# Residual rows made in the causal stage, and another order of VectorE's work in the cosine projection

**Profile.** One profiled execution on the slowest core, in us unless ns is written; L12 is line 12 of the kernel. 1 busy time (PEld: TensorE's weight loads), 2 busy tenths in 40 slices (PEclk: granted clock), 3 DMA queues, 4 the chain that ended last, 5 costly groups with the idle time before them and its releaser, 6 DMA issues. The chain is left out here.

```text
span 2334.7 us, 58035 instructions
## 1 busy us (share of the span) xinstructions
PE 1692.6 (72%) x18220; PEld 1098.5 (47%) x18220; DVE 1594.4 (68%) x3058; ACT 1323.7 (57%) x2431; POOL 790.7 (34%) x1492
## 2 busy tenths in 40 slices
PE   3669999985554788888651697464799999751997
PEld 2424444444433455555451586232344444351886
DVE  7769999978966677777541132897799999652332
ACT  3658888882332676676510243476688888720443
POOL 4411111113444555555447254122111111055344
PEclk9779999998966899999955799787799999955999
DMA  5643333321224222222112565334332232142441
GB/s 164 211 95 106 112 102 111 105 77 48 68 93 140 71 77 81 78 77 80 33 53 102 184 228 177 104 126 127 82 81 80 81 80 78 32 138 86 125 119 53
DMA packets 254089, 237.29 MB, mean 102 GB/s; under 512 B 82307, under 2 KB 221663, under 8 KB 253968
## 3 DMA queue, kind: packets, MB, share of 16 engines
q1 hardware_dynamic: 242640, 210.73, 31.4%
q0 software_dynamic: 11328, 25.04, 3.1%
HBM read 142.13 MB, written 94.73 MB: 101 GB/s over the span
## 5 line engine op out<-in xcount | busy, mean ns | idle before, releaser
L1018 DVE TENSOR_REDUCE plain_neg<-plain_max 128x4 f32<-128x1024 f32 x512 | 607.3, 1219 | 91.0 <-PE plain_max L808 88.6
L1135 ACT ACTIVATE plain_prob<-plain_exp 128x1024 f32<-128x1024 f32 x512 | 510.0, 1022 | 55.8 <-PE plain_exp L897 49.6
L1018 DVE TENSOR_REDUCE causal_neg<-causal_max 128x6 f32<-128x768 f32 x256 | 238.8, 954 | 96.3 <-PE causal_max L815 95.0
L910 PE MATMUL plain_exp<-plain_prob,plain_vst 128*9 128x256 f32 x4096 | 271.6, 383 | 30.6 <-ACT plain_prob L1135 30.3
L1090 POOL TENSOR_TENSOR plain_msp<-plain_neg,plain_nil 128x16 bf16<-128x16 f32 x128 | 28.2, 220 | 679.7 <-DVE plain_neg L1018 679.7
L808 PE MATMUL plain_max<-kept_kst,kept_qst 48*128 48x256 bf16 x2048 | 193.6, 279 | 88.9 <-DVE plain_neg L1018 49.2
L1135 ACT ACTIVATE causal_prob<-causal_exp 128x768 f32<-128x768 f32 x256 | 196.9, 809 | 69.3 <-PE causal_exp L897 67.1
L897 PE MATMUL plain_exp<-kept_qst,kept_kst 50*128 50x256 bf16 x2048 | 200.8, 274 | 5.6 <-DMA kept_qst<-plain_mrow 4.2
L1099 POOL TENSOR_SCALAR_AFFINE_SELECT causal_prob<-causal_prob 128x512 f32<-128x512 f32 x256 | 162.3, 634 | 0.0
L910 PEld LDWEIGHTS plain_exp<-plain_prob,plain_vst 128*9 128x9 f32 x4096 | 87.5, 90 | 145.2 <-ACT plain_prob L1135 64.4
L808 PEld LDWEIGHTS plain_max<-kept_kst,kept_qst 48*128 48x128 bf16 x2048 | 77.3, 95 | 147.8 <-DVE plain_neg L1018 76.8
(11 more groups left out here) (306 smaller groups left out, 3708.5 us busy)
## 6 DMA issues: line engine op xcount, KB each, us to landing
kept_qst<-qk_stacks SPq DMA_DIRECT2D x192, 96.0 KB
kept_kst<-qk_stacks SPq DMA_DIRECT2D x192, 96.0 KB
e_wx<-w_experts SPq DMA_DIRECT2D x35, 514.5 KB
qk_stacks<-plain_parts SPq DMA_DIRECT2D x32, 384.0 KB, 2.6
kept_qst<-qk_stacks SPq DMA_DIRECT2D x192, 64.0 KB
kept_kst<-qk_stacks SPq DMA_DIRECT2D x192, 64.0 KB
qk_stacks<-cosine_parts SPq DMA_DIRECT2D x32, 384.0 KB, 2.6
slots<-plain_empty SPq DMA_DIRECT2D x16, 645.0 KB, 3.3
```

The lines of the kernel that those rows point to most:

```text
L910: i = nc.tensor.matmul(place[32 * g:32 * g + VW, q0:T], vst[:, k, kt, h, :], prob[:, h // 2, h % 2, T * kt:T * kt + T - q0], start=kt == 0 ...
L1018: nc.vector.tensor_reduce(neg[:, k % 2, :, :, p].rearrange("p t x -> p x t"), scores, AX.X, ALU.max, negate=True).then_inc(s_read, 1)
L1135: nc.scalar.activation(prob[:, p, :, 0:SW], exp_ring[EXP_AT[p]][:, :, 0:SW], ACT.Exp, scale=SCALE)\
```

**Old kernel.**

| what | value |
|---|---|
| time, median of 3 (lowest to highest) | 2339.08 us (2338.49 to 2341.52) |
| profiled execution, its time / its span | 2336.71 us / 2334.7 us |
| busy: PE, DVE, ACT, POOL | 72%, 68%, 57%, 34% |
| 535.5 to 641 us, queries projection: DVE, PE, ACT, POOL busy | 97.01, 59.26, 35.69, 45.80 us of 105.5 |
| 748 to 1161 us, causal attention: DVE, PE, ACT, POOL busy | 297.15, 331.92, 273.95, 221.89 us of 413 |
| 1470 to 1625 us, cosine projection: DVE, PE, ACT, POOL busy | 136.27, 92.28, 109.85, 38.09 us of 155 |

**Computes.**

```python
x = x + _L0_attn_ref(_layernorm(x), ...)
x = x + _L0_ffn_ref(_layernorm(x), ...)      # its residual is the layer-normed input y
x = x + _L1_attn_ref(_layernorm(x), ...)
x = x + _L1_ffn_ref(_layernorm(x), ...)

def _L0_ffn_ref(y, ...):
    y = y + mla_attention(rmsnorm(y, norm1_w), Wq, Wdkv, Wuk, Wuv, Wo, ln_g, ln_b)   # causal
    y = y + moe(rmsnorm(y, norm2_w), ...)
    return y

def _L1_attn_ref(x, ...):
    q, k, v = split(x @ Wqkv)                 # 16 heads of 8
    q = rms_norm(q, q_scale); k = rms_norm(k, k_scale)
    attn = softmax(q @ k.T * 8 ** -0.5)
    return (attn @ v).reshape(...) @ Wproj + bproj
```

**Change tried.** The queries projection wrote the layer-normed row to `m.y` and multiplied it by `rr` in a second pass. Now `rr` is multiplied by `rstd` once, one pass makes the projection's operand straight from `m.x`, and the causal attention writes the row of `m.y` itself, one row per unit between its third and fourth maximum. Apart from that, in `cosine` VectorE's step begins with `subtract_high` (the rest), ahead of `normalize`, `to_unit` and `sum_squares`; before, it stood between `to_unit` and `sum_squares`.

```diff
@@ project, VectorE
                 nc.vector.reciprocal(rr[:, :], rr[:, :]).then_inc(r_made, 1)
                 dve.wait_ge(r_made, 4)
+                nc.vector.tensor_tensor(rr[:, :], rr[:, :], rstd[:, :], ALU.mult).then_inc(r_made, 1)
+                dve.wait_ge(r_made, 5)
...
-                    mean, inv = stat[:, bass.ds(n, 1), 0], rstd[:, bass.ds(n, 1)]
-                    dst, row = row_of(m.y, n) if queries else xn[:, u % XN, t, :], row_of(src, n)
+                    mean, inv = stat[:, bass.ds(n, 1), 0], (rr if queries else rstd)[:, bass.ds(n, 1)]
+                    dst, row = xn[:, u % XN, t, :], row_of(src, n)
...
-                    nc.vector.tensor_scalar(dst, row, mean, inv, ALU.subtract, ALU.mult)\
-                        .then_inc(ordered if queries else normed, 1)
-                if queries:
-                    for t in range(TT):
-                        n = n0 + t
-                        dve.wait_ge(ordered, b * TT + t + 1)
-                        nc.vector.tensor_scalar(xn[:, u % 2, t, :], row_of(m.y, n), rr[:, bass.ds(n, 1)], None, ALU.mult)\
-                            .then_inc(normed, 1)
+                    nc.vector.tensor_scalar(dst, row, mean, inv, ALU.subtract, ALU.mult).then_inc(normed, 1)
...
             def step(j, u):
+                if cosine:
+                    run(subtract_high, j, u, -LAG)
                 run(normalize, j, u, XN)
                 if cosine:
                     run(to_unit, j, u, -1)
@@
-                run(subtract_high, j, u, -LAG)
+                if not cosine:
+                    run(subtract_high, j, u, -LAG)
@@ attend, VectorE
+            def residual_row(j, k):
+
+                n = j * (BATCHES * TT) + k
+                one = bass.ds(n, 1)
+                y, x = (a[:, one, :].rearrange("p o d -> p (o d)") for a in (m.y, m.x))
+                nc.vector.tensor_scalar(y, x, m.x_stat[:, one, 0], m.x_rstd[:, one], ALU.subtract, ALU.mult)\
+                    .then_inc(row_made, 1)
+
             def add_output(j, k):
 
                 b = j * BATCHES + (k - 1) // 2 - 1
                 dve.wait_ge(proj_ready, b + 1)
+                if causal:
+                    dve.wait_ge(row_made, (b + 1) * TT)
...
                     if p == 1 and has_normalize(j, k):
                         normalize(j, k)
+                    if p == 2 and causal and has_unit(j, k, 0):
+                        residual_row(j, k)
```

More of the change, by code:

```diff
@@ L199, in project @@
         STORES = 1 + has_v
-        ordered = sem("ordered")
         if plain or rope:
@@ L694, in attend @@
         proj_ready, added = sem("proj_ready"), sem("added")
-        masked, biased = sem("masked"), sem("biased")
+        masked, biased, row_made = sem("masked"), sem("biased"), sem("row_made")
         bias = None if causal else m.out_bias if m.serial == 1 else m.proj_bias
```

**Forecast.** VectorE was taken to set the queries beat and to wait on ScalarE's high part in the cosine projection. Serial stages add: 2339 - 24 (queries) + 12 (causal) + 34 (cosine) = 2361 us; predicted 2360, range 2337 to 2378.

**Effect.** The edit cost 0.66% of the run time.

The changed kernel took 2355.51 us (median of 3, 2352.45 to 2357.43) against 2339.08 us: ratio 1.0066, 95% interval 1.0043 to 1.0089. 2360 us had been forecast, with a range of 2337 to 2378.

A forecast was written before the change was run, and what follows sets the result against it.

The forecast's parts named there:

- Cosine projection, forecast 34 us lost: Cosine projection, 32 batches: VectorE idles 1.7 us awaiting the high part; new beat 5.4 us, 1.1 more, about 34 us lost.
- the rest waits for the high part, which ScalarE makes only after the roots, and those need the sums: Cosine projection: sums, now last in the step before, end at 1551.29, high part at 1552.97; VectorE idles 1.7 us.
- Queries projection, forecast 24 us gained: Queries projection, 32 batches: VectorE sets the beat and loses its second pass, 0.7 to 0.8 us a batch, about 24 us.
- TensorE and ScalarE would have little slack left: Queries projection: after the gain of 0.7 to 0.8 us a batch, TensorE and ScalarE have little slack left.
- Causal attention, forecast 12 us lost: Causal attention, 64 units: one added 0.33 us pass each, partly absorbed in VectorE's idle time; 0.2 us a unit, 12 us lost.

**Why the prediction came out nearly right, and where its reasons were short.**

**The main cause: in the cosine projection VectorE waits some 1.7 us in every batch for a high part that ScalarE makes late.** The change puts the rest (the value less its high part) first in VectorE's step, right behind the sums of squares of the step before. The profile shows 57.9 us of VectorE's waiting ahead of the 32 rests, 2.1 us before, and the batch takes 5.39 us in place of 4.27. With the old order put back and the residual rows left where the change puts them, the kernel took 2317.65 us against 2336.46 us for the kernel before on that chip, a gain of 0.9%; the order costs some 34 us and turns it into a loss of 0.7%. With the new order kept and the wait removed (rest one batch later, high part first on ScalarE, eight buffers) it took 2301.4 against 2338.13 us.

**Cosine projection, forecast 34 us lost: 34.4 by the traces.** A batch of 5.4 us, 1.7 of them idle, was forecast, and 5.39 came on the mean. The normalisation fell from 1.38 to 0.60 us, as forecast, because it now runs before GpSimd's subtraction starts. The Trainium skill has the rule behind this in "SBUF — State Buffer", section "SBUF: two separate sides": VectorE and GpSimd share a pair of ports, and when a GpSimd operation and a VectorE pass that uses the pair meet, whichever starts first keeps it for the whole instruction. The trace agrees: the longest of the 64 passes took 1200 ns beside the subtraction of 1153 ns before, and 346 ns after.

**The step that was incomplete: "the rest waits for the high part, which ScalarE makes only after the roots, and those need the sums".** With the roots moved behind the high part on ScalarE only 0.4 us of the 1.7 us went and the kernel took 2348.09 us, where this reason alone asks for 2304. A second chain lies under the first: units on VectorE, their turn on TensorE (0.65 us), scaling (0.84) and high part (0.63) on ScalarE, then the rest, with only the sums of one batch between units and rest. With that chain cut alone (the rest one batch later) the queue still binds, 2349.69 us. Either of the two holds almost all of the wait: 49.1 and 52.5 of the 57.9 us were left. Each alone, removed, took 8.8 and 6.2 us off the cosine projection in the profiled executions; the times fell by some 4 and 2 us, with the changed kernel's own place on that chip known to within 5 us. Both removed, with eight buffers, took off 49.8 us. The prediction's price was right because the chain that it named is the longer of the two, by 0.4 us; that a second one stood so close behind it was not seen.

**Queries projection, forecast 24 us gained: 23.5.** VectorE sets the beat there and one of its two passes over each row went; the batch fell from 3.08 to 2.27 us. That TensorE and ScalarE would have little slack left did no harm.

**Causal attention, forecast 12 us lost: 6.3.** The direction was right, the term was sized double, and this is most of what the forecast total is off: 0.2 us a unit had been taken without working it out, 0.1 came (6.3 us / 64). The 64 passes have 24.1 us of busy time. VectorE's busy time in the stage rose by 18.9 us (301.6 to 320.5), as a pass overlaps its neighbours a little; 12.6 us of this came out of its idle time, 7.8 of them ahead of the maxima and 4.3 ahead of the pass that adds the output. The 6.3 us that are left fell almost wholly in the odd units: from a unit's first maximum to that of the next unit took 5.38 us on the mean, 5.21 before, and in even units 6.99 and 6.97.

**What to carry to other kernels.**

When a stage of an in-order engine is moved to the front of its step, follow what it needs back through the other engines' queues and through the data: what it used to stand behind was the work that hid that latency, and removing a stall of 0.78 us is worth nothing if 1.7 us of waiting appear. A wait can have two bonds of almost equal length; cut one and little moves, so test them together before calling a cause wrong. A longer lag may need more buffers: with four of them the store of an old batch became the next wait (37.4 us), with eight it was gone.

**What the hardware showed that was not expected.**

A VectorE pass that GpSimd holds up ends a fixed short time behind GpSimd's operation, so what a hold costs depends on how much of that operation is left. In the cosine projection before, 27 normalisation passes of some 340 ns started 0.04 to 0.15 us into GpSimd's subtraction of 1153 ns. They took 1084 to 1200 ns, and each ended 0.08 us behind the subtraction (81 to 85 ns). One of them, in VectorE's and GpSimd's timelines before:

```profile
1551.21 1.12 DVE L339 TENSOR_SCALAR cosine_xn<-kept_rows,kept_x_stat,kept_x_rstd 128x128 f32 x1
```

```profile
1551.10 1.15 POOL L300 TENSOR_TENSOR cosine_parts<-cosine_rest,cosine_parts 128x512 bf16<-128x512 f32 x1 [3.32 <-ACT cosine_parts L624]
```

The residual rows of the causal stage are the same kind of pass, beside GpSimd's selects of 634 ns. In VectorE's and GpSimd's timelines after:

```profile
934.73 0.42 DVE L1040 TENSOR_SCALAR kept_rows<-kept_rows,kept_x_stat,kept_x_rstd  x1
```

```profile
934.44 0.63 POOL L1108 TENSOR_SCALAR_AFFINE_SELECT causal_prob<-causal_prob 128x512 f32<-128x512 f32 x1
```

This row starts 0.29 us into the select and ends 0.08 us behind it. So do 30 of the 64: they started 0.29 to 0.36 us into a select, took 357 to 424 ns and ended 78 to 82 ns behind it. Another 31 started 0.49 to 0.54 us into one and took 336 to 343 ns, as the three that met none did. The select thus seems to hold the pass as the subtraction does, but adds only some 0.08 us, as most of a pass's 0.34 us goes by during the hold. That fits a hold of the ports for GpSimd's whole instruction, the rule of the Trainium skill's "SBUF — State Buffer", section "SBUF: two separate sides", with the reservation that GpSimd's spans are rough.

The rest met the subtraction too when the lag brought them together (up to 1234 ns for a pass of 680). The same section of that Trainium skill page counts VectorE's passes with two SBUF inputs, which the rest is, among those that the shared ports can hold up; the 1234 ns agree.
